# A second mixture of experts that goes through DRAM both ways instead of through one-hot matrices

**Profile.** How to read it: one execution, slowest core, us unless ns; L and a number is a source line. 1 busy time by engine, 2 the same in 40 slices (tenths; PEclk the granted TensorE clock), 3 DMA queues, 4 the chain that set the end, 5 groups by cost and what they waited for, 6 DMA issues and landing times.

```text
span 235.3 us, 4407 instructions
## 1 busy us (share of the span) xinstructions
PE 211.2 (90%) x1612; PEld 164.9 (70%) x1615; DVE 119.1 (51%) x415; ACT 79.8 (34%) x231; POOL 52.6 (22%) x86
## 2 busy tenths in 40 slices
PE   6999999898996999997898797998886999999982
PEld 3956568786765999996655777996643776776661
DVE  0071479774501332312850466666259658664942
ACT  2003525444269555530047112333321231321301
POOL 8043041007780544460300000001160000000000
PEclk9979999965589999999999799999999599999998
DMA  6959994981113699103069100000000000000001
GB/s 213 262 140 291 307 356 118 375 338 32 47 44 71 170 368 353 59 33 91 17 203 437 74 3 0 4 0 3 0 0 0 3 0 0 4 0 0 0 3 47
DMA packets 14711, 26.29 MB, mean 112 GB/s; under 512 B 4486, under 2 KB 9014, under 8 KB 14434
## 3 DMA queue, kind: packets, MB, share of 16 engines
q1 hardware_dynamic: 13010, 24.07, 30.2%
q0 software_dynamic: 1680, 1.94, 3.7%
HBM read 21.38 MB, written 4.81 MB: 111 GB/s over the span
## 4 chain that ended last, share of the span: by engine, by line
PE 76%; DVE 10%; ACT 6%; DMA 4%; issue 2%; POOL 0%; DVEq 0%; SPq 0%
PE ps L1303 72%; PE ps L1313 2%; DMA patchesT<-in_patchesT 1%; DMA o_tok<-o_rows 1%; PE ps L1677 1%; ACT attnT L728 1%; DVE dots_m L1110 1%; DMA o_rows<-o_sb,result_row 1%; ACT hid_b L703 1%; DVE h L1068 1%; DVE bn L787 1%; PE ps L1550 1%; ACT L697 1%; ACT L696 1%; ACT aoT L734 0%
## 5 line engine op out<-in xcount | busy, mean ns | idle before, releaser
L505 POOL TENSOR_TENSOR ln_rstd<-ln_var,minus_half 119x1 f32<-119x1 f32 x15 | 8.3, 557 | 69.8 <-DVE ln_var L795 69.6
L703 ACT ACTIVATE hid_b<-ps,w_ring 128x128 f32<-128x128 f32 x64 | 18.1, 365 | 10.9 <-PE ps L1303 7.1
L1241 DVE TENSOR_SCALAR back<-ps,slot_col 128x272 fp32r<-128x272 f32 x32 | 15.7, 497 | 11.6 <-PE ps L1303 11.6
L537 POOL DMA_INDIRECT o_rows<-o_sb,result_row x16 | 15.5, 970 | 20.7 <-DVE o_sb L1043 20.7
L580 ACT COPY xT<-ps 128x119 f32<-128x119 f32 (+1 forms) x20 | 4.9, 251 | 41.9 <-PE ps L1313 35.5
L1303 PE MATMUL ps<-w_ring,hid_b 128*128 128x128 f32 x128 | 17.1, 277 | 1.2 <-ACT hid_b L703 1.2
L1303 PE MATMUL ps<-xbT,w_ring 128*128 128x128 f32 x128 | 16.8, 275 | 0.0
L1303 PEld LDWEIGHTS ps<-w_ring,hid_b 128*128 128x128 f32 x128 | 15.5, 192 | 1.7 <-ACT hid_b L703 1.7
L1043 DVE TENSOR_TENSOR o_sb<-ps,b_all 128x128 f32<-128x128 f32 x16 | 4.7, 292 | 23.3 <-PE ps L1303 19.2
L1303 PE MATMUL ps<-filler 128*128 128x512 bf16 x45 | 14.2, 449 | 1.7 <-DVE filler L843 1.5
L1303 PEld LDWEIGHTS ps<-xbT,w_ring 128*128 128x128 f32 x128 | 15.5, 192 | 0.0
(11 more groups left out here) (242 smaller groups left out, 427.7 us busy)
## 6 DMA issues: line engine op xcount, KB each, us to landing
w_ring<-in_w_routed SPq DMA_DIRECT2D x16, 514.0 KB
m<-in_m SPq DMA_DIRECT2D x2, 2048.0 KB, 10.1
rooms<-zeros SPq DMA_DIRECT2D x8, 330.0 KB, 7.1
patchesT<-in_patchesT SPq DMA_DIRECT2D x6, 272.0 KB, 4.8
xb<-rooms SPq DMA_DIRECT2D x16, 66.0 KB
w_s<-in_w_s SPq DMA_DIRECT2D x2, 512.0 KB, 7.5
w_qkv<-in_w_qkv SPq DMA_DIRECT2D x1, 768.0 KB
b_all<-in_b_all SPq DMA_DIRECT2D x1, 512.0 KB
```

Source lines behind the costliest of these rows:

```text
L505: nc.gpsimd.tensor_tensor(ln_rstd[:, g:g + 1], ln_var[:, g:g + 1], minus_half[:], ALU.pow).then_inc(rstd_ready, 1)
L537: nc.gpsimd.indirect_dma_start(o_rows[:], bass.IndirectOffsetOnAxis(ap=result_row[:, b:b + 1], axis=0), o_sb[:, b, :], None).then_inc(o_sc ...
L703: nc.scalar.activation(hid_b[:, b % RING, c, :], ps[:, b % 2, c * BS:(c + 1) * BS], ACT.Gelu, bias=w_ring[:, b % WRING, FF + c:FF + c + 1] ...
L1241: nc.vector.tensor_scalar(halves(back[:, (u // 2) % 8, :])[:, u % 2], ps[0:PAIR, 4 + u % 2, 0:HALF], slot_col[:, 0:1], None, ALU.is_equal) ...
```

**Timings so far.**

| | before |
|---|---|
| median of 3 runs | 239.47 us (238.03 to 240.11) |
| profiled execution, its own time | 237.12 us |
| its span in the profile | 235.3 us |
| PE, DVE, ACT, POOL busy | 90%, 51%, 34%, 22% |
| granted TensorE clock, mean | 0.931 |

**Task.**

```python
def _moe(x, Wg, W1, b1, W2, b2):          # T = 544, D = H = 128, N = 32, K = 2
    probs = softmax(x_flat @ Wg)
    vals, idx = top_k(probs, K); vals = vals / vals.sum(-1)
    rank = how many earlier (token, k) chose the same expert
    keep = rank < C                        # C = ceil(1.25 * BT * K / N) = 43
    buf = zeros(N, C, D) with x_flat[token] at [expert, rank] where kept
    h = relu(buf @ W1 + b1); o = h @ W2 + b2
    y = sum over k of o[expert, rank] * vals * keep
    return where(no choice of the token was kept, x_flat, y)
```

**Change tried.** The second mixture takes the way of the first. Each group of tokens picks its two experts behind its own layer norm, among the attention steps of later groups. An output slot is expert * 1024 + rank, computed by TensorE with counting matrices; GpSimd scatters each normalised row, with its return address in a 129th column, to `rooms2` (two scatters a group). Three pieces of pairs of experts are loaded, 48 rows an expert, at partitions 0 and 64. Each of 16 pairs is transposed, multiplied up and down, and scattered (112 rows, 0 to 47 and 64 to 111 in use, those between and unused ones to spare rows) to `o_rows`. The rows of a token's two choices now lie side by side in `o_rows`, in both mixtures; a group is loaded as 112 rows by one DMA, the last as 64, the remaining rows by two more DMAs for all groups. TensorE, VectorE and ScalarE get a written order for the last stages of attention instead of a loop. 32 filler multiplications stand ahead of the first pair (22 stood ahead of the ranks before). The softmax for the weights is taken over the two chosen logits alone.

```diff
+PAIRS = EM // 2
 ROOM = 64
-PAIR = 2 * ROOM
-FAR = 64
+TAKEN = 48
+WHOLE = 112
+WHOLE_LAST = 64
+STRIDE = 1024
+PIECES = ((0, 2), (2, 8), (8, PAIRS))
+LAST = G - 1
...
+        def whole(g):
+            return WHOLE if g < LAST else WHOLE_LAST
+        def pair_rows():
+            return o_rows[SPARE:, :].rearrange("(t k) d -> t (k d)", k=2)
+        def load_main(eng, tile, loaded_sem, g):
+            n = whole(g)
+            eng.dma_start(tile[0:n, g, :, :].rearrange("p k d -> p (k d)"),
+                          pair_rows()[g * GT:g * GT + n]).then_inc(loaded_sem, 16)
+        def load_rest(eng, tile, rest_sem):
+            eng.dma_start(tile[WHOLE:GT, 0:LAST, :, :].rearrange("p g k d -> p g (k d)"),
+                          pair_rows()[0:LAST * GT].rearrange("(g p) c -> p g c", p=GT)[WHOLE:GT]).then_inc(rest_sem, 16)
+            eng.dma_start(tile[WHOLE_LAST:rows(LAST), LAST, :, :].rearrange("p k d -> p (k d)"),
+                          pair_rows()[LAST * GT + WHOLE_LAST:T]).then_inc(rest_sem, 16)
...
+            sp.dma_start(rooms2.rearrange("(e r) d -> e r d", e=EM)[:, 0:TAKEN, :].rearrange("e r d -> e (r d)").rearrange(
+                "e (a c) -> e a c", a=12), zeros[0:EM, 0:TAKEN * RW // 12].unsqueeze(1).to_broadcast([EM, 12, TAKEN * RW // 12])
+                         ).then_inc(rooms2_zero, 16)
...
-            picked_rows = o_rows[SPARE:, :].rearrange("(k t) d -> t k d", k=2)
             for g in range(G):
-                sp.dma_start(o_tok[0:rows(g), g, :, :], picked_rows[g * GT:g * GT + rows(g)]).then_inc(o_loaded[g], 16)
+                load_main(sp, o_tok, o_loaded[g], g)
...
+            expert_rows = rooms2.rearrange("(j two r) d -> two r j d", two=2, r=STRIDE)
+            sp.wait_ge(xb2_zero, 1)
+            sp.wait_ge(scattered2, 16 * 2 * G)
+            for p, (first, past_) in enumerate(PIECES):
+                for half in range(2):
+                    sp.dma_start(xb2[ROOM * half:ROOM * half + TAKEN, first:past_, :],
+                                 expert_rows[half, 0:TAKEN, first:past_, :]).then_inc(x2_loaded[p], 16)
+            sp.wait_ge(o2_scattered, 16 * PAIRS)
+            load_main(sp, o2_tok, o2_loaded[0], 0)
+            load_main(sp, o2_tok, o2_loaded[2], 2)
+            load_main(sp, o2_tok, o2_loaded[4], 4)
...
+            nc.gpsimd.memset(xb2[:], 0.0).then_inc(xb2_zero, 1)
...
+            def scatter2(g):
+                n = rows(g)
+                pool.wait_ge(slot_ready, g + 1)
+                pool.wait_ge(xn_ready, 3 * G + g + 1)
+                for k in range(2):
+                    if k == 1:
+                        pool.wait_ge(xm_ready, G + g + 1)
+                    nc.gpsimd.indirect_dma_start(
+                        rooms2[:], bass.IndirectOffsetOnAxis(ap=slot[0:n, g, k:k + 1], axis=0),
+                        xm[0:n, g, k, :], None).then_inc(scattered2, 16)
+            def spread_rows2(j):
+                past_ = ROOM + TAKEN
+                pool.wait_ge(o2_ready, j + 1)
+                nc.gpsimd.indirect_dma_start(
+                    o_rows[:], bass.IndirectOffsetOnAxis(ap=result_row2[0:past_, j:j + 1], axis=0),
+                    o2_sb[0:past_, j, :], None).then_inc(o2_scattered, 16)
+            pool.wait_ge(rooms2_zero, 16)
+            rstd(3, range(0, BY_POW))
+            for g in range(G):
+                scatter2(g)
+            for j in range(PAIRS):
+                spread_rows2(j)
...
+                act.wait_ge(up2_done, j + 1)
                 for half in range(2):
+                    e = 2 * j + half
+                    at = 2 * ROOM * half + ROOM * half
+                    nc.scalar.activation(hid2[:, e, :], ps[:, 2 + j % 2, at:at + ROOM],
+                                         ACT.Relu, bias=moe_b1[:, e:e + 1]).then_inc(hid2_ready, 1)
+            for j in range(PAIRS):
+                rectified(j)
+            act.wait_ge(o2_scattered, 16 * PAIRS)
+            load_rest(act, o2_tok, o2_rest_loaded)
+            load_main(act, o2_tok, o2_loaded[1], 1)
+            load_main(act, o2_tok, o2_loaded[3], 3)
...
+            def pick2(g):
+                n = rows(g)
+                dve.wait_ge(logits_done, G + g + 1)
+                own = ps[0:n, ROUTER_BANK[g], GT:GT + EM]
+                step(nc.vector.max(top8[0:n, g, :], own))
+                nc.vector.max_index(top_i[0:n, g, :], top8[0:n, g, :], own).then_inc(picks_ready, 1)
+            def mark2(g):
+                n = rows(g)
+                shape = [n, 2, EM]
+                dve.wait_ge(picks_ready, G + g + 1)
+                nc.vector.tensor_tensor(marks2[0:n, g], iota[0:n].unsqueeze(1).to_broadcast(shape),
+                                        top_i[0:n, g, 0:2].unsqueeze(2).to_broadcast(shape),
+                                        ALU.is_equal).then_inc(pick_marked, 1)
+            def place2(g):
+                n = rows(g)
+                dve.wait_ge(rank2_done, g + 1)
+                step(nc.vector.tensor_tensor(place_of[0:n], marks2[0:n, g],
+                                             ps[0:n, ROUTER_BANK[g], GT + EM:GT + 2 * EM].unsqueeze(1).to_broadcast([n, 2, EM]),
+                                             ALU.mult))
+                with nc.allow_low_precision(reason="whole numbers below 2**24"):
+                    nc.vector.tensor_reduce(slot[0:n, g, :], place_of[0:n], AX.X, ALU.add).then_inc(slot_ready, 1)
...
+            aggregate(3, 3)
+            place2(2)
+            normalised3(3)
+            attended(4)
+            aggregate(3, 4)
+            pick2(3)
+            mark2(3)
+            normalised3(4)
+            place2(3)
+            pick2(4)
+            mark2(4)
+            place2(4)
+            dve.wait_ge(slot_ready, G)
...
+            def slots_in(j):
+                for p, (first, past_) in enumerate(PIECES):
+                    if j == first:
+                        dve.wait_ge(x2_loaded[p], 32)
                         nc.vector.tensor_tensor(
+                            result_row2[:, first:past_], xb2[:, first:past_, D:D + 1].bitcast(U32).rearrange("p b a -> p (b a)"),
+                            spare_row[:, first:past_], ALU.max)
+                dve.wait_ge(x2_turned, j + 1)
+                nc.vector.tensor_copy(x2T[:, j, :], ps[:, j % 2, 0:2 * ROOM]).then_inc(x2T_ready, 1)
...
+            slots_in(0)
+            slots_in(1)
+            for j in range(PAIRS):
+                if j + 2 < PAIRS:
+                    slots_in(j + 2)
+                pair_biased(j)
...
+            def first_pair(g):
+                n = rows(g)
+                dve.wait_ge(o2_loaded[g], 16)
+                dve.wait_ge(o2_rest_loaded, 32)
+                nc.vector.scalar_tensor_tensor(h[0:n, g, :], o2_tok[0:n, g, 0, :], pair_w2[0:n, g, 0:1], h[0:n, g, :],
+                                               ALU.mult, ALU.add).then_inc(first_paired, 1)
...
+                dve.wait_ge(first_paired, g + 1)
+                nc.vector.scalar_tensor_tensor(ymoe[0:n, g, :], o2_tok[0:n, g, 1, :], pair_w2[0:n, g, 1:2], h[0:n, g, :],
+                                               ALU.mult, ALU.add).then_inc(result_ready, 1)
...
-            gather(0, 0)
-            gather(0, 1)
-            pe.wait_ge(w_split, 1)
-            weight_rows(0)
-            turn(weight_ready, [1] * G, weight, w_turned, (wT_ready, G), True, bank=3, banks=4)
-            for q in range(QS):
-                moe_up(q, 0)
-                if q == 0:
-                    pe.wait_ge(wT_ready, 2 * G)
-                spread(8 * q)
-                moe_up(q, 1)
-                weight_cast(q)
-                spread(8 * q + 1)
-                if q + 1 < QS:
-                    gather(q + 1, 0)
-                spread(8 * q + 2)
-                if q + 1 < QS:
-                    gather(q + 1, 1)
-                spread(8 * q + 3)
-                if q >= 1:
-                    combine(q - 1, 0)
-                else:
-                    mm(ps[:, 6, 0:HALF], moe_b2[:], weightT[0:EM, 0:HALF], True, False)
-                spread(8 * q + 4)
-                if q >= 1:
-                    combine(q - 1, 1)
-                else:
-                    mm(ps[:, 7, 0:HALF], moe_b2[:], weightT[0:EM, HALF:T], True, False)
-                spread(8 * q + 5)
-                if q + 1 < QS:
-                    weight_rows(q + 1)
-                spread(8 * q + 6)
-                moe_down(q, 0)
-                spread(8 * q + 7)
-                moe_down(q, 1)
-            combine(QS - 1, 0)
-            combine(QS - 1, 1)
-            pe.wait_ge(yT_ready, 1)
-            for g in range(G):
-                nc.tensor.transpose(ps[0:rows(g), g, 0:D], yT[:, cols(g)], ident[:]).then_inc(y_turned, 1)
...
+            slot_ranks(1)
+            turn_attn(4, 0)
+            router_logits(2)
+            turn_attn(4, 1)
+            project(3)
+            attend(4)
+            slot_ranks(2)
+            project(4)
+            router_turn(3)
```

(189 more changed lines are left out.)

651 lines of the change are left out of this document (212 added, 439 removed).

**Predicted.** With one-hot work gone, DRAM latencies and GpSimd, which issues every scatter, set the end: terms of 39.9 us behind attention save 24.8. 239.5 less 24.8 plus 1 was given as 215.5 us, between 208 and 224.

**Effect.** Run time went down by 9.6%.

The kernel with the change took 216.06 us (median of 4 runs, 215.38 to 216.91), beside 238.88 us before (238.03 to 240.11); the ratio is 0.9043, with a 95% interval of 0.8987 to 0.9098. (Ratios leave disturbed runs out, so they can differ a little from those of the medians.) The profiled execution has a span of 213.6 us, 21.7 less than the 235.3 of before.

The account below looks back on a forecast made before the run.

Parts of the forecast that it names:

- The sum behind attention: From the last addition of attention's projection to h to the kernel's end: 39.9 us, 24.8 less than before.
- routing of the last group: Behind attention's last projection: layer norm, logits, top two and slot of the last group take an estimated 5.5 us.
- queueing and first scatter: On GpSimd behind the last group's slots: waiting in the queue and its first scatter take 2.1 us.
- landing of the dispatch: Second mixture's trip into DRAM: 2.2 us from the start of the last scatter to its landing, priced by the first mixture.
- load to first transpose: Second mixture, behind the landing of the dispatched rows: 2.9 us from the load to its first use.
- first pair: Second mixture: the first pair of experts, behind the load of its rows, takes 2.2 us.
- fifteen pairs: Second mixture: the pairs of experts behind the first take 15.5 us, at GpSimd's pace of about 1.03 us.
- weighted sums: End of the second mixture, between the load of the returned rows and the store: 1.5 us.
- GpSimd sets the pace of about 1.03 us: Second mixture's pairs: a scatter holds GpSimd 0.97 or 1.09 us, so GpSimd with its waits paces them.
- A pair needs some 0.7 us of TensorE: Second mixture: one transpose and four multiplications of about 0.15 us each need some 0.7 us per pair of experts.
- Ahead of attention's end: Router work between attention steps, a GpSimd memset, 0.8 MB more zeroing and 1 MB of biases may cost 1 us.
- The strongest way to the other side: Back-to-back scatters each take 2.2 us: pairs 17 us more, dispatch up to 8, total 242 us; slower given 0.05.

**Why the prediction met the number, and which of its steps missed.**

The change sends the second mixture's tokens through DRAM both ways instead of through one-hot matrices on TensorE, and picks the experts of each group of tokens while attention still runs. The prediction was 215.5 us, 24.0 below the 239.47 us then known; measured were 216.06 us beside 238.88, which is 22.8 less. Its direction and size hold, but two errors of several us cancelled, and the total was closer than the runs can tell: taken at other times the kernel before had medians of 233.88 and 240.12 us and the kernel with the change 218.60. (The last step of the sum, 239.5 less 24.8 plus 1, gives 215.7 and not 215.5.)

**The main cause.** Counted from the start of the last addition of attention's projection to h (the mark) to the end, the kernel went from 64.7 to 46.7 us, 18.0 us less. Two things make it, and by the runs the second is the larger. With the same kernel but all routing put behind attention, this stretch took 59.5 us: the way through DRAM alone is worth 5.2 us. Routing each group beside attention is worth the other 12.8 us, at a price of 1.2 us in attention (17.4 us from its first to its last such addition, against 16.2). Of the 12.8 us, 7.1 are the chain of layer norm, logits, top two and ranks for five groups behind each other: with it behind attention the slots of the last group came 12.3 us behind the mark, and with early routing 5.2. Another 3.9 us are dispatch scatters, which early routing hides: in the late version ten of them ran back to back on GpSimd, one every 1.41 us, and the last one started 6.1 us behind the last slots, where it is 2.2 with early routing. With five of them left out it was 0.9, and the stretch took 51.7 us. The last 1.8 us were lost behind the dispatch, mostly as the late version ran its first pairs at half clock.

The prediction put the gain down to the removed one-hot work, and early routing only as a term of 5.5 us and as a cost ahead. The split has its limits. The late version had its slots in 12.5 us. The kernel before needed 10.4 behind the mark for all groups at once (three groups' logits were formed ahead of it), so up to some 2 us of what early routing is worth may be the way in which the late version is written. The 64.7 us come from one trace, in which the granted clock was 0.50 from 184 to 188 us. Early routing with the one-hot matrices kept was not tried; the routing stretch it could shorten was 10.4 us of the old chain, of which 5.4 remain in the new one.

**The sum behind attention: 39.9 us predicted, 46.7 measured.** Term by term:

| term | predicted | measured |
|---|---|---|
| routing of the last group | 5.5 | 5.4 (166.9 to 172.3) |
| queueing and first scatter | 2.1 | 2.0 (to 174.3) |
| landing of the dispatch | 2.2 | 2.9 (to 177.2) |
| load to first transpose | 2.9 | 3.7 (to 180.9), 1.4 of it fillers |
| first pair | 2.2 | 3.1 (to 184.0) |
| fifteen pairs | 15.5 | 18.7 (to 202.75) |
| landing of the return | 2.2 | 2.3 (to 205.0) |
| load to first use | 2.9 | 2.5 (to 207.6) |
| weighted sums | 1.5 | 3.7 (to 211.3) |
| store | 2.9 | 2.3 |

- *"GpSimd sets the pace of about 1.03 us"*: the engine was right and the pace was not. Scatters follow at 1.25 us, 0.94 busy and 0.30 between. With every second return scatter left out, the last one started 2.9 us sooner and the end came 3.5 us sooner: GpSimd is what paces the pairs.
- *"A pair needs some 0.7 us of TensorE"*: 1.07 us. The step took the 64 matmul records for 64 multiplications, but one in float32 is two records, so one of the up multiplications costs 0.31 us and not 0.15. It did not move the time, as GpSimd is still slower.
- *The landing of a dispatch scatter*: 2.9 us, where the landing of 2.2 was borrowed from the return of the first mixture. The Trainium skill, "DMA: Bandwidth & Descriptors", section "Anatomy of one DMA — SWDGE (gpsimd) path", puts about 2.0 us of fixed cost on such a DMA, mostly the receipt of the write. The 2.3 and 2.9 us here agree with it as a floor.
- *The first pair*: 3.1 us and not 2.2, at a granted clock of 1.00; and the load took 3.7 us and not 2.9, as the fillers ended 1.4 us behind its landing.
- *The weighted sums*: 3.7 us and not 1.5. The second group's load, behind two small ones on ScalarE's queue, was used 1.3 us later than the first's. The other 2.4 us are VectorE's nine operations behind it, one every 0.27 us; all ten of them take more than the 1.5 us even with every load landed.

**Ahead of attention's end: 1 us lost was predicted, 3.7 us won were measured.** This is the error that cancelled most of the other. The step said that the router work put between the attention steps costs time, as TensorE is nearly full there. It was not quite full. From the first to the last addition of a projection to h, before and then after:

```profile
152.20:170.60 18.40, 16.36 (x180) 14.15 (x180) 9.75 (x34) 7.04 (x18) 2.19 (x4) 1.00 0.00 1
```

```profile
149.50:166.90 17.40, 17.23 (x194) 15.12 (x193) 12.78 (x53) 9.20 (x24) 5.73 (x7) 1.00 0.05 12
```

The columns are the stretch, its length, the busy time and count of PE, PEld, DVE, ACT and POOL, the granted clock, the DMA share and GB/s. TensorE idled 2.0 of 18.4 us before, 1.7 of them in waits for ScalarE's copies, and 0.2 of 17.4 after, both at a granted clock of 1.00. Four other traces with early routing took 17.3 or 17.4 us here and the two with late routing 16.2, all at 1.00. So the router work costs 1.2 us in this stretch against none of it. Against the kernel before, which had the logits of three groups and five fillers there, the new one is 1.0 us shorter, as its written order fills those waits (the order was not tried by itself). This 1.0 of the 3.7 us is the change's. The other 2.7 us lie ahead of the first such addition, and the spread of the runs covers them. It started at 152.2 us before, and at 149.5, 150.3, 152.2 and 153.6 in four traces of the new code with nothing different up to there. What the added zeroing and biases cost cannot be told from that. The difference is seen in the granted clock in the two kernels' first profiles (before, then after):

```profile
45.00:70.00 25.00, 23.37 (x105) 18.34 (x105) 12.93 (x71) 10.79 (x31) 13.62 (x12) 0.66 0.39 139
...
132.00:140.00 8.00, 8.00 (x58) 6.53 (x58) 4.34 (x11) 0.67 (x2) 0.00 (x0) 0.85 0.01 2
```

```profile
45.00:70.00 25.00, 22.09 (x101) 16.79 (x101) 12.27 (x68) 11.75 (x31) 13.70 (x12) 0.73 0.32 111
...
132.00:140.00 8.00, 6.78 (x54) 5.20 (x53) 5.70 (x16) 0.99 (x3) 0.00 (x0) 1.00 0.31 69
```

A run of 52 matmul records from 131 us on took 8.25 us before and 6.72 after, on the same work. With only the fillers ahead of the first pair left out, an edit far behind it, it took 8.23, so it is not the change that made it short. So 19.0 of the 21.7 us between the two profiled executions can be put down to the change, as far as one trace of before can show it: 18.0 behind the mark, where the new kernel took 46.7 us in both of its traces, and 1.0 in attention.

**The strongest way to the other side** was that scatters issued back to back each take their landing time of 2.2 us. They do not: they overlap, at 1.25 us on the way back and 1.39 to 1.41 on the way in.

**Loading 112 rows a group instead of 119** was not priced. With one load of all 119 rows the second mixture's loading and summing took 7.1 us instead of 6.3, and the first mixture's load to first use took 2.59 us instead of 3.33: loading 112 rows gains nothing over both. **The 32 fillers** ahead of the first pair ended 1.4 us behind the landing of its data, but without them the first pairs ran at a granted clock of 0.50 and the stretch grew by 0.9 us. Loading 48 rows and scattering 112 instead of 64 and 128 was not tried by itself; in the traces a scatter keeps GpSimd 942 ns with 112 rows and 970 with 128, which is 0.4 us over sixteen.

**What to carry to other kernels.**

Before a stage is moved to DRAM, count its scatters and multiply by their pitch, not by their busy time, and then ask which of them, and how much of the work that they wait for, can run beside another stage: here that was worth more than the multiplications that went away. Take the cost of a multiplication from its records only after checking how many records one makes. Where the stage ahead of a change runs at a changing clock, set a mark behind it and compare stretches, as two totals may agree with a sum by accident.

**What the runs showed of the hardware.**

- Indirect scatters from GpSimd with nothing left to wait for start 0.30 us behind the end of the one before: 1.25 us from start to start for 112 rows of 512 bytes, 1.39 to 1.41 for 119 rows of 528 bytes in `xm`.
- Several of them are in flight at once; the last one landed 2.3 us behind its start although three others had been issued in the 4 us ahead of it.
- TensorE's granted clock was down at 0.50 (1.2 of 2.4 GHz) during the last routing steps behind attention, with fillers (172 to 175 us) and without (174 to 176 us). A run of fillers brought it back to 1.00 from 178 us on, ahead of the first pair; without them TensorE idled for 7.8 us, the clock was still at 0.50 and a pair of experts took 1.89 us against 1.07.
- The stretch up to the mark took 166.9, 167.6, 169.5 and 171.0 us in four traces with the same code up to there, while the stretch behind it was 46.7 us in both traces of the unedited kernel.
